# A fused two-layer transformer block: the context products of the first attention move from odd to even steps

### What is the reference?

```python
# layer 0 attention: x is (2, 1024, 128), 16 heads of 64, causal
qkv = jnp.einsum('bsh,hf->bsf', x, wqkv).reshape(b, s, 3, H, D)
q, k, v = (qkv[:, :, 0], qkv[:, :, 1], qkv[:, :, 2])
q = rope_alternate(q, pos)
k = rope_alternate(k, pos)
q = q / jnp.sqrt(jnp.float32(D)).astype(q.dtype)
logits = jnp.einsum('bqhd,bkhd->bhqk', q, k)
probs = jax.nn.softmax(logits + causal, axis=-1)
ctx = jnp.einsum('bhqk,bhkd->bqhd', probs, v).reshape(b, s, H * D)
return jnp.einsum('bsf,fh->bsh', ctx, wo)
```

### What was edited?

The context products of tile p stand at the end of step 2p + 4 instead of 2p + 5, and their scaling at the start of VectorE's step 2p + 5 instead of 2p + 6. The steps of everything else, the buffers and the arithmetic stay as they are.

```diff
@@ -348,7 +348,7 @@
     ITEMS = GROUPS * N
     width = [(i + 1) * P for _, _, i in tiles for _ in range(U)]
     chunks = [-(-w // BANK) for w in width]
-    TURN, INVERT, CONTEXT, NORMALISE = 2, 3, 4, 6
+    TURN, INVERT, CONTEXT, NORMALISE = 2, 3, 4, 5
     TOTAL = ITEMS + NORMALISE + 1
     turns, inv_at = [], {}
     for n in range(TOTAL):
@@ -582,7 +582,7 @@
                     turn_inverse(p).then_inc(t_done, 1)
                 if 0 <= n - TURN < ITEMS:
                     turn(n - TURN)
-                p = tile_at(n, CONTEXT + U - 1)
+                p = tile_at(n, CONTEXT)
                 if p is not None:
                     context(p)
             for half in range(OUTS):
```

### What did one profiled run look like?

The page is one execution under the profiler, slowest core; times in us unless marked ns, Lnnn a source line. Parts: engine busy times, 40 slices in busy tenths (PEclk is TensorE's granted clock), DMA queues, the critical chain, the costliest instruction groups (busy, mean ns, idle before and its releaser), DMA issues. The chain is left out here.

```text
span 1277.5 us, 26149 instructions
## 1 busy us (share of the span) xinstructions
PE 1101.3 (86%) x9462; PEld 743.8 (58%) x9464; DVE 849.4 (66%) x1923; ACT 667.1 (52%) x1493; POOL 330.8 (26%) x370
## 2 busy tenths in 40 slices
PE   6799999999999999999968899578888888541897
PEld 4477777767777677777755797432333332231577
DVE  5787777777777777877763343678888884445333
ACT  2766666666666666666532122236776677511220
POOL 2433222222232322220003102380111112011672
PEclk9899999999999999999986999799999999855899
DMA  4100410010100100010025374122200000040342
GB/s 156 34 18 16 135 26 10 18 18 2 30 6 18 18 18 14 5 26 11 2 67 162 104 224 123 33 34 34 35 2 2 2 2 2 1 123 4 77 77 30
DMA packets 59653, 54.92 MB, mean 43 GB/s; under 512 B 14944, under 2 KB 49680, under 8 KB 59408
## 3 DMA queue, kind: packets, MB, share of 16 engines
q1 hardware_dynamic: 51440, 45.62, 13.9%
q0 software_dynamic: 4352, 5.38, 2.2%
q10 hardware_dynamic: 3744, 2.36, 0.6%
HBM read 34.20 MB, written 11.60 MB: 36 GB/s over the span
## 5 line engine op out<-in xcount | busy, mean ns | idle before, releaser
L763 ACT ACTIVATE prob<-score,negmax 128x128 f32<-128x128 f32 (+7 forms) x256 | 191.8, 749 | 41.0 <-DVE negmax L650 39.3
L650 DVE TENSOR_REDUCE negmax<-score 128x1 f32<-128x128 f32 (+7 forms) x256 | 192.0, 750 | 21.4 <-PE score L530 19.0
L1712 ACT ACTIVATE PT<-st 128x512 f32<-128x512 f32 (+3 forms) x360 | 154.9, 503 | 57.6 <-PE st L1614 55.3
L547 PE MATMUL probT_ps<-identf,prob 128*128 128x128 f32 x1152 | 175.1, 276 | 9.8 <-DVE probT L605 8.2
L547 PEld LDWEIGHTS probT_ps<-identf,prob 128*128 128x128 f32 x1152 | 131.3, 141 | 59.4 <-issue 45.8
L568 PE MATMUL ctx_ps<-probT,V 128*64 128x128 f32 x2304 | 154.0, 278 | 0.0
L1763 DVE TENSOR_REDUCE parts<-mx 128x2 f32<-128x1024 f32 (+3 forms) x160 | 137.3, 899 | 25.1 <-PE mx L1590 24.0
L605 ACT COPY probT<-probT_ps 128x128 f32<-128x128 f32 (+3 forms) x192 | 87.0, 453 | 121.9 <-PE probT_ps L547 84.9
L605 DVE COPY probT<-probT_ps 128x128 f32<-128x128 f32 (+3 forms) x192 | 112.2, 584 | 56.2 <-PE probT_ps L547 40.0
L568 PEld LDWEIGHTS ctx_ps<-probT,V 128*64 128x64 f32 x2304 | 123.1, 136 | 22.4 <-issue 22.2
L724 POOL TENSOR_TENSOR parts<-turned,parts 128x512 f16<-128x512 f32 x56 | 64.8, 1158 | 226.2 <-ACT parts L744 226.2
(11 more groups left out here) (300 smaller groups left out, 1965.7 us busy)
## 6 DMA issues: line engine op xcount, KB each, us to landing
w_expert<-stacked SPq DMA_DIRECT2D x24, 512.0 KB, 3.7
Qs<-QK SPq DMA_DIRECT2D x16, 256.0 KB, 3.9
stacked<-L_ffn_W SPq DMA_DIRECT2D x2, 2048.0 KB, 14.0
Qs<-QK SPq DMA_DIRECT2D x16, 128.0 KB, 2.5
Qs<-QK SPq DMA_DIRECT2D x32, 64.0 KB, 2.1
w_down_all<-L_ffn_W SPq DMA_DIRECT2D x8, 256.0 KB, 4.5
w_up<-L_ffn_w SPq DMA_DIRECT2D x8, 256.0 KB, 3.7
w_down<-L_ffn_w SPq DMA_DIRECT2D x8, 256.0 KB, 4.5
```

What stands on the lines that cost most here:

```text
L547: last = pe.transpose(probT_ps[q % 2][:, (j % 4) * P:(j % 4 + 1) * P], prob[m % 2][:, j * P:(j + 1) * P], c.identf[:])
L650: dve.tensor_reduce(negmax[:, m % 4:m % 4 + 1], score[m % 2][:, 0:width[m]], AX_X, ALU.max, negate=True).then_inc(maxed, 1)
L763: act.activation(prob[m % 2][:, 0:width[m]], score[m % 2][:, 0:width[m]], ACT.Exp, bias=negmax[:, m % 4:m % 4 + 1], accum_out=total[:, p % ...
L1712: act.activation(PT[e % RINGS][:, r, 0:width], score_bank(n)[:, 0:width], ACT.Exp)\
```

### What were the times without the change?

| | |
|---|---|
| time, median of 3 runs | 1284.41 us (1282.15 to 1287.59) |
| the profiled execution | 1279.28 us, span 1277.5 us |
| TensorE matmul (PE) | 1101.3 us, 86% of the span |
| TensorE weight loads (PEld) | 743.8 us, 58% |
| VectorE (DVE) | 849.4 us, 66% |
| ScalarE (ACT) | 667.1 us, 52% |
| GpSimd (POOL) | 330.8 us, 26% |

### What was predicted before the run?

The prediction took TensorE to bound the first attention, busy 570.27 of 590 us. A loss of 16 us less a gain of 6 made 10 us slower, taken as 8 for overlapping waits: 1292 us, within 1278 to 1305.

### What happened to the run time?

Run time went up by 2.0%.

The changed kernel takes 1309.29 us (1307.74 to 1310.21, median of 4 runs) beside 1283.28 us for the kernel before (median of 4 runs) on the same chip: a ratio of 1.0196, 95% interval 1.0171 to 1.0220, so 26 us slower. Its profiled execution took 1307.74 us, with a span of 1305.9 us.

What follows compares the result with a forecast made beforehand.

Steps and rivals of the forecast that it cites:

- In the other pairs of steps VectorE has about a microsecond to spare, and I put nothing there.: First attention, step pairs outside the once-in-four-steps rotation case: VectorE has about a microsecond of slack, so no loss was counted.
- The scaling ahead of the row maximum was to delay the inverse by 0.25 us, 64 times: 16 us.: First attention, stretches with a rotation: scaling before the row maximum makes the inverse about 0.25 us later, 64 times, 16 us lost.
- TensorE's waits for the bank copies were to fall by 6 us.: First attention, transposes reusing two banks: context products between them remove 6 us of TensorE's 7.6 us waits for VectorE's copies.

### Why was the prediction wrong?

The prediction was right that the kernel gets slower and wrong on how much: it gave 1292 us with a range to 1305, and 1309.29 us was measured, 26 us over the kernel before and not 8. It left out the largest cost, and the largest one that it had rested on a false mechanism. Below, a tile is wide with many key blocks and narrow with few. The steps come in pairs with narrow or with wide scores, and, but for the last group of heads, a pair with narrow scores begins with a projection. The time of a step runs from one product that adds the mask to the next.

**The main cause, which the prediction left out.** TensorE's side jobs (projections, value products, turned parts, outputs) all write the one PSUM bank `side`, and each waits until the last one's result is read. A wide tile's context takes up to 2 us and used to stand between the value products and the next projection; this gave ScalarE time for its copy of 0.6 us. Moved one step ahead, it no longer covers that copy, and the projection waits: the weight loads' waits for the values went from 0.4 to 17.2 us. Two comparisons put the price at 12 us. With the value products left out of both kernels, the changed one is 13.9 us slower and not 26; and with the value products put ahead of the scores, and their copy ahead of ScalarE's copy of the transposed probabilities, the changed kernel takes 1296.91 us, 12.4 us less. With only the wide tiles moved, the kernel is 37 us slower; with only the narrow ones, 5 us faster.

**"In the other pairs of steps VectorE has about a microsecond to spare, and I put nothing there."** This is the step that failed. Those are the pairs with narrow scores, with the projections, and by the count of steps they lose 15.8 us net, 37.9 if only the wide tiles move. The prediction had looked at the inverse row sums alone and not at who reads `side`. With the value products left out of both kernels these pairs lose nothing.

The slack also wasn't there for all inverses. At two places of each group of heads the transposes behind the projection have eight key blocks, and the inverse stands ahead of them. The wide row maximum now runs behind the context and not under it, and `inv_b` comes late. In the changed kernel TensorE pauses 0.80 us for it at one of these places in each of the first seven groups, 1.14 us once at the other, and 1.73 and 0.82 us in the last group; before, there was no such pause. In the first seven groups the copy `inv_b` itself took 1.18 us there and not 0.23, beside a GpSimd operation, which would account for the 0.80 us alone. But with the value products ahead of the scores it took 0.23 us again, and the pause was 0.82 us all the same, so the late row maximum is enough for a pause of this length. Two more terms have no run of their own either. The wait for VectorE's sum with the outputs (5.6 us on the weight loads' list) has the form of the wait for the values. The last group, with no projections, took 5.8 us longer (65.9 after 60.1). These three are read from the traces; no run took one of them away by itself.

**The scaling ahead of the row maximum was to delay the inverse by 0.25 us, 64 times: 16 us.** A rotation lies ahead of the inverse only 56 times, as the last group has no projections, which would make 14 us. That size looks right, since the steps with wide scores got 13.6 us longer when only the narrow tiles were moved, but the reason is not, so the match is luck. With all contexts in even steps and only the scaling back at its old place, the kernel took 1312.17 us, no better than 1309.29. By the times of both engines, what sets the inverse there is GpSimd. VectorE's copy `inv_b`, from SBUF to SBUF, ended 0.09 us after GpSimd's rotation sum whether it started 0.47 or 0.28 us behind the start of that sum. The prediction took the 0.53 us of such a copy for VectorE's own work; with no GpSimd operation beside it the copy takes 0.23. Where TensorE waits for the copy, it is 1.61 to 1.64 us from the end of the rotation on VectorE to the inverse on TensorE at most places, in the kernel before, in the changed one and with the scaling back. So the wait grew because TensorE arrives earlier: it had saved its waits at the transposes just ahead, and stands them again at the inverse. This was no loss of its own but two thirds of the next gain given back.

**TensorE's waits for the bank copies were to fall by 6 us.** Right in kind and too small: with only the narrow tiles moved, the narrow-score pairs took 20.5 us less. The context between two sets of transposes also shortens pauses that the row for VectorE's copies doesn't hold: those ahead of the transposes for which the profile shows no releaser fell from 44.5 to 24.9 us. With the 13.6 us given back, the net was 7 us less by the steps and 5 us by the time.

The sum: the runs give +12 for the values' bank and -5 to -7 for the narrow tiles with their wait at the inverse. For the rest, about 20 us, the traces name the outputs' reader (5 to 6), the inverse ahead of eight-block transposes (7) and the last group (6).

The Trainium skill, SBUF — State Buffer, section "Who interferes with whom", says that VectorE in a mode that uses both its ports contends with GpSimd, and that the one that issues first gets the shared pair for its whole instruction while the other is blocked. The trace agrees in what it shows of VectorE: of the 74 copies `inv_b` that overlap a GpSimd operation in the kernel before, the 55 that began behind it end 0.08 to 0.09 us after it, and the 19 that began 0.10 to 0.17 us ahead of it take 0.23 us, as alone. In which mode the copy runs no row shows. By that rule a copy started earlier behind the same GpSimd operation gains nothing, which fits the run with the scaling put back: 1312.17 us after 1309.29.

### What carries over to other kernels?

When work is moved in a software pipeline, list for every bank and buffer which operations stand between its last writer and its next one, before and after, not only those of the tensors that the moved work touches: a long product was here the cover of a copy that it has nothing to do with. Moves of narrow and of wide tiles are two changes, and they can have opposite signs; half of this one (the narrow tiles) is 0.43% faster, the whole 1.96% slower. A wait removed on the bounding engine pays only up to the next wait whose releaser runs on a chain of its own.

### What did the runs show of the hardware?

VectorE's copy of 128x128 f32 within SBUF takes 0.23 us when no GpSimd operation overlaps it (54 of 54 in the kernel before) and up to 0.68 us when one that began first is under way. In the changed kernel seven copies, one in each of the first seven groups, took 1.18 to 1.19 us beside GpSimd's 1.16 us, which had begun 0.05 us earlier, and TensorE stood until their end:

```profile
323.02 1.16 POOL L724 TENSOR_TENSOR parts<-turned,parts 128x512 f16<-128x512 f32 x1 [5.92 <-ACT parts L744]
323.07 1.19 DVE L659 COPY inv_b<-inv 128x128 f32<-128x128 f32 x1
...
324.40 0.30 PE L556 MATMUL probT_ps<-identf,inv_b 128*128 128x128 f32 x1 [0.80 <-DVE inv_b L659]
```

The list of waits puts this down to VectorE; only the two engines' lines side by side show that the releaser's own duration follows GpSimd's. The spans of GpSimd are rough by the profile's own word, but of the 55 copies that began behind one in the changed kernel 48 end 0.08 to 0.09 us after it. That GpSimd holds the copy is read from the times at which both end; no run moved GpSimd's work to test it.
